# The experts' second products take their output banks from a ring of three instead of a pair

## What was changed

The halves of `down` and of the bias product are numbered through, n = 2u + p, and write banks 6, 7, 2, 6, 7, 2, ... in turn. Half n waits until the addition of half n - 3 is done, where it waited for that of n - 2. Bank 2 holds one product of `fold`, before the first expert, and nothing else.

```diff
+        def y_bank(u, p):
+            return bank[(6, 7, 2)[(2 * u + p) % 3]]
...
-                        y = bank[6 + p][:, (k % 2) * D:(k % 2 + 1) * D]
+                        y = y_bank(u, p)[:, (k % 2) * D:(k % 2 + 1) * D]
...
             def free_y(g, x_, p):
-                u = y_use[g, x_]
-                if u:
-                    e.wait_ge(s_y_add, 2 * u + p - 1)
+                n = 2 * y_use[g, x_] + p
+                if n >= 3:
+                    e.wait_ge(s_y_add, n - 2)
...
-                            m = e.matmul(bank[6 + p][:, (k % 2) * D:(k % 2 + 1) * D], combT[0:2 * X, k * P:(k + 1) * P],
+                            m = e.matmul(y_bank(y_use[g, X], p)[:, (k % 2) * D:(k % 2 + 1) * D], combT[0:2 * X, k * P:(k + 1) * P],
...
-                            m = three(e, bank[6 + p][:, (k % 2) * D:(k % 2 + 1) * D],
+                            m = three(e, y_bank(y_use[g, x_], p)[:, (k % 2) * D:(k % 2 + 1) * D],
```

## What the kernel has to compute

```python
xn = layernorm(x)
msg = einsum('nf,rfo->rno', xn, weight)[rel, src] * norm * sigmoid(gate)     # rows are gathered
x = x + relu(segment_sum(msg, dst)) + mix(xn)                               # mix: linear attention, 8 heads
t = layernorm(x)
probs = softmax(t @ router_w.T);  combine = the two largest, normalised, 0 elsewhere
out = t
for e in range(8):
    h = gelu(t @ w1[e] + b1[e])
    y = h @ w2[e] + b2[e]
    out = out + combine[:, e:e + 1] * y
x = x + out
```

## Where the time went without the edit

| | |
|---|---|
| time, median of 3 runs | 1873.97 us (1873.87 to 1875.1) |
| profiled execution | 1872.99 us, its span 1871.2 us |
| TensorE matmul busy | 1789.5 us, 96% of the span |
| VectorE busy | 1174.2 us, 63% |
| ScalarE busy | 772.5 us, 41% |
| GpSimd busy | 775.2 us, 41% |
| granted TensorE clock, mean | 0.987 of full speed |

### Profiler output for the unedited kernel

How to read it: one execution, slowest core, us unless ns; L and a number is a source line. 1 busy time by engine, 2 the same in 40 slices (tenths; PEclk the granted TensorE clock), 3 DMA queues, 4 the chain that set the end, 5 groups by cost and what they waited for, 6 DMA issues and landing times.

```text
span 1871.2 us, 30573 instructions
## 1 busy us (share of the span) xinstructions
PE 1789.5 (96%) x11137; PEld 1601.4 (86%) x11137; DVE 1174.2 (63%) x3496; ACT 772.5 (41%) x1428; POOL 775.2 (41%) x812
## 2 busy tenths in 40 slices
PE   6999999999999799999699999999999999999988
PEld 5887888888888699998689998999899989899988
DVE  6554555544443667666657677677686776767764
ACT  5555666555554433332033334334243342432443
POOL 2000000000000476677776666666566666566600
PEclk9999999999999999999899999999999999999999
DMA  6665777655555664443443343433424333333300
GB/s 224 236 239 211 281 281 281 256 216 219 213 220 206 260 233 143 143 148 116 143 125 113 108 127 89 130 112 109 124 86 135 110 108 110 93 119 114 113 16 17
DMA packets 113914, 296.06 MB, mean 158 GB/s; under 512 B 18120, under 2 KB 73792, under 8 KB 104420
## 3 DMA queue, kind: packets, MB, share of 16 engines
q1 hardware_dynamic: 75236, 189.63, 27.4%
q0 software_dynamic: 38528, 104.46, 18.9%
HBM read 162.70 MB, written 131.32 MB: 157 GB/s over the span
## 4 chain that ended last, share of the span: by engine, by line
PE 87%; DVE 6%; POOL 2%; issue 2%; ACT 1%; DMA 1%; DVEq 0%; SPq 0%; ACTq 0%
PE bank L51 22%; PE bank L53 21%; PE bank L52 21%; PE bank L1343 16%; POOL plain L587 2%; PE bank L1332 2%; PE bank L1408 1%; PE bank L1236 1%; DVE plain L955 1%; PE bank L1448 1%; DVE plain L988 1%; PE bank L1211 1%; PE bank L1389 1%; DVE parts L617 0%; PE bank L1398 0%
## 5 line engine op out<-in xcount | busy, mean ns | idle before, releaser
L587 POOL DMA_INDIRECT plain<-messages,idxT x784 | 764.4, 975 | 984.5 <-issue 825.9
L51 PE MATMUL bank<-parts 128*128 128x512 f32 (+2 forms) x2232 | 812.8, 364 | 30.4 <-DVE plain L988 21.3
L53 PE MATMUL bank<-parts 128*128 128x512 f32 (+2 forms) x2232 | 785.9, 352 | 0.0
L52 PE MATMUL bank<-parts 128*128 128x512 f32 (+2 forms) x2232 | 784.9, 352 | 0.0
L51 PEld LDWEIGHTS bank<-parts 128*128 128x128 f32 x2232 | 426.2, 191 | 83.0 <-issue 33.6
L53 PEld LDWEIGHTS bank<-parts 128*128 128x128 f32 x2232 | 424.4, 190 | 55.0
L52 PEld LDWEIGHTS bank<-parts 128*128 128x128 f32 x2232 | 426.2, 191 | 46.4
L1343 PE MATMUL bank<-plain 128*128 128x128 f32 x3136 | 390.7, 279 | 22.7 <-DMA plain<-messages,idxT 19.0
L1343 PEld LDWEIGHTS bank<-plain 128*128 128x128 f32 x3136 | 376.0, 195 | 29.3 <-DMA plain<-messages,idxT 21.4
L1162 ACT ACTIVATE plain<-bank,small 128x512 f32<-128x512 f32 (+1 forms) x208 | 135.3, 663 | 373.8 <-PE bank L53 370.5
L660 DVE TENSOR_SCALAR plain<-bank,plain 128x256 f32<-128x256 f32 x392 | 171.0, 478 | 163.6 <-PE bank L53 110.0
(11 more groups left out here) (150 smaller groups left out, 984.7 us busy)
## 6 DMA issues: line engine op xcount, KB each, us to landing
messages<-plain SPq DMA_DIRECT2D x49, 2048.0 KB, 6.9
parts<-xnT_scratch SPq DMA_DIRECT2D x20, 1024.0 KB, 5.5
xnT_scratch<-parts SPq DMA_DIRECT2D x98, 128.0 KB, 3.2
plain<-messages,idxT POOLq DMA_INDIRECT x784, 2.8
w_parts<-parts SPq DMA_DIRECT2D x32, 256.0 KB, 2.4
parts<-w_parts SPq DMA_DIRECT2D x4, 2048.0 KB, 20.3
plain<-in_x SPq DMA_DIRECT2D x48, 128.0 KB, 6.9
plain<-in_x SPq DMA_DIRECT2D x10, 512.0 KB, 4.3
```

Of the source, the lines that this page charges most:

```text
L51: e.matmul(out, left(0), right(0), start=start, stop=False)
L52: e.matmul(out, left(0), right(1), start=False, stop=False)
L53: return e.matmul(out, left(1), right(0), start=False, stop=stop)
L587: e.indirect_dma_start(msg[:, b % SLOTS, j, :], None, table_rows, bass.IndirectOffsetOnAxis(idxT[:, j, b:b + 1], 0)).then_inc(s_gather[b % ...
```

## On the chip

The kernel now needs 1.4% less time.

The changed kernel takes 1848.45 us (median of 4 runs, 1846.86 to 1850.43) where the kernel before took 1873.92 us beside it (1873.31 to 1875.1): 25.5 us less, ratio 0.9862 with a 95% interval of 0.9847 to 0.9877. The span of the profiled execution fell by 24.7 us, from 1871.2 to 1846.5 us.

A forecast was written before the change was run, and what follows sets the result against it. The prediction took TensorE to bound the stage, waiting for VectorE's additions. Shortened waits gave 6 + 10 + 2, about 18 us, less 2 us taken back, about 16 us: 1858 us, range 1851 to 1867.

The forecast's parts named there:

- TensorE bounds the stage, and the waits for the additions are what can be gained: TensorE's waits for additions of y: 21.3 us in 18 weighted waits, 2.3 us in 4 bias waits; no work removed.
- A wait shrinks by at most the length of a first half, 1.5 us; shorter ones vanish: Product halves on TensorE: four longest waits, together 11.0 us, give 6 us; the other 14 share 10.3 us, nearly all goes.
- The sum, about 18 us: TensorE's waits for additions: 6 us from the longest, 10 from the other weighted ones, 2 from the bias waits.
- the prediction's stretch: The profile rows from which the prediction counted 4 bias waits on TensorE, 2.3 us in total.
- May take back 2 us: Gathers that now arrive late, or a wait on another of VectorE's results, may cost TensorE 2 us of the gain.
- The clock, named as the strongest way to end slower: Moved stalls might slow 24 matmuls in each of 12 groups, 0.21 against 0.13 us: 23 us, about 1881 us; slower, chance 0.02.

## Afterwards

### Why the gain was larger than predicted

The main cause of the measured gain is that TensorE no longer stands still before an expert's second product until VectorE, held up by the routing or normalisation of the next group, has added the product before. These late starts cost 22.2 us less after the change, of 24.7 us by which the profiled span fell. Three runs show it: with the three banks but the old wait the kernel took 1874.23 us, as before (1874.9 us); with two banks and the additions moved ahead of the next group's work on VectorE it took 1846.79 us, as after the change; and with both, 1843.3 us, so that the two take away the same waits.

- **TensorE bounds the stage, and the waits for the additions are what can be gained: right.** The listed waits for them fell from 24.1 to 5.0 us, the matmuls' busy time hardly changed (1789.5 to 1787.1 us), and no other wait took their place.
- **A wait shrinks by at most the length of a first half, 1.5 us; shorter ones vanish: right.** Waits listed as 2.3, 2.4, 2.3 and 4.0 us became 0.7, 0.9, 0.9 and 2.5 us and moved before the second half; all others went. The prediction's arithmetic left 11.0 - 6.0 = 5.0 us, and 5.0 us is what is listed. When the second half also had to wait for the second pair of additions, it began 0.78 us later in its turn (3.32 us after the first half, against 2.54 us), and the kernel took 1853.26 us.
- **The sum, about 18 us: the term that was mis-sized.** It was added up from the idle times as they are listed, and these begin at the recorded end of the matmul ahead, although the next one can start before it. By starts, a wait listed as 0.48 us had cost 0.73 us, 0.25 us more, and the late starts gave back 22.2 us, not 18. Of these 4.2 us, 3.1 are the listing: 19.1 us of listed waits went, and 22.2 us by the starts. The wait at 947 us that the prediction's stretch left out is another 0.5 us, and 0.6 us is rounding, since the terms of the sum add up to 18.6 us.
- **"May take back 2 us": wrong.** Nothing came back. The gather that TensorE waits for cost 1.4 us before and after, and VectorE, which the prediction took to catch up before the next product, did.
- **The clock, named as the strongest way to end slower: it fell out the other way.** The prediction let shorter stalls inside a product bring on the lower clock more often. The rows show that it was the long stalls of before that had it behind them: the granted clock was 0.57 in the 4 us after the late start at 1542.5 us and in the 8 us around the one at 1820.9 us, and 1.00 and 0.79 at these places after the change, at the second of which the longest wait that is left, 2.5 us, still stands. The other matmuls of the experts ran 2.0 us faster in all, and 4.0 us faster in the kernel where the additions come first and both places show 1.00.

So 16 us forecast, plus 2 that the prediction took off and that did not come back, 4.2 of mis-sized waits, 2.0 of clock and 0.5 that the changed kernel was ahead before the experts, is 24.7 us, the difference of the two spans; that of the medians is 25.5 us. The 0.5 us is no effect of the change: with the three banks and the old wait, which gave no gain, the first expert's second product began 1.5 us earlier than in the kernel before (946.3 and 947.8 us).

### What to carry to other kernels

When an engine waits for a buffer, ask first why its reader is late: here VectorE had 30% of the stage free (642.98 us busy of the 921 us from 950 us on) and only did other work first, and moving one step in its order was worth as much as a third bank. One buffer more hides a delay up to the length of the work that fits into it (1.5 us here) and no more; both together left no such wait at all. Price TensorE's waits by the starts of its matmuls, since the idle that is listed for a wait can be a third short (0.48 for 0.73 us).

The Trainium skill, page "Perfetto Trace Analysis", section "Matmuls", says that independent groups of matmuls should rotate through banks so that emptying one overlaps the next group's matmuls. The runs agree where the rotation lets the wait be for an older addition, 1848.45 us, and show that the rotation by itself, with the wait unchanged, is worth nothing, 1874.23 us.

### What was not expected of the hardware

A wait listed as 2.3 or 2.4 us in the stage was followed by a stretch at 1.2 GHz at one place in the profiled kernel before (from 1542.5 us), and by none at two others: the granted clock was 1.00 from 1154 to 1160 us and from 1309 to 1315 us, around late starts at 1158.4 and 1312.9 us. Here are these two windows:

```profile
1154.00:1160.00 6.00, 3.74 (x23) 3.06 (x22) 5.79 (x31) 3.57 (x5) 3.45 (x4) 1.00 0.31 89
1309.00:1315.00 6.00, 3.62 (x31) 3.46 (x30) 5.83 (x23) 2.02 (x4) 3.29 (x4) 1.00 0.16 47
```

In the run with three banks and the old wait, the same wait as the first of these two was followed by the lower clock (0.72 in the window):

```profile
1156.00:1162.00 6.00, 5.12 (x31) 5.15 (x32) 5.40 (x15) 0.93 (x2) 0.85 (x1) 0.72 0.16 45
```

So stalls of one length may or may not cost clock, and the price of one is not to be had from its length alone. VectorE's additions from a bank overlap: four in a row take 1.65 us where one is listed with 0.475 us, so each begins 0.39 us after the one before, and the price of several in a row is read from their run, not from the mean.
